# Moving two batches of a quantised FFN into freed buffers and banks, with new orders on all engines

## The chip, the cores and the metric

One Trainium2 chip, eight cores. Each core works on its own four of the 32 batches and holds all weights; the cores exchange nothing. The metric is the device time in microseconds of the slowest core. Each core has the engines PE (TensorE, with PEld for its weight loads), DVE (VectorE), ACT (ScalarE), POOL (GpSimd) and SP (SyncE, which here only issues DMAs). Every engine runs its own list of instructions strictly in the order in which it is written.

## The reference, cut to what matters

For each batch, x is 128 tokens x 1024 and ctx is 128 x 1024:

```
x = x + tanh(g0) * softmax(LN(x) @ ctx.T) @ ctx                        # layer 0 attention
x = x + tanh(g1) * routed low-rank product of LN(x)  (8 heads, rank 16) # layer 0 FFN
Q = LN(x) @ Wq.T + bq;  K = ctx @ Wk.T + bk
x = x + tanh(g2) * softmax(Q @ K.T / 32) @ ctx                          # layer 1 attention
h = bf16(LN(x));  qg, sg = int8 codes and row scale of h*inv_gate;  qu, su = those of h*inv_up
inter = clip(silu(qg @ w_gate.T * sg * s_wgate) * (qu @ w_up.T * su * s_wup), -10, 10)   # 512 wide
qi, si = int8 codes and row scale of bf16(inter)*inv_inter
x = x + tanh(g3) * (qi @ w_down.T * si * s_wdown)                       # layer 1 FFN
```

## The kernel before

The layer 1 scores are computed as LN(x) @ G, where G = Wq.T @ (Wk @ ctx.T + bk) is made ahead. This is the *projection*: 24 chunks of eight units each, `project.0` to `project.191`. Chunks 0 to 7 give K.T (512 tokens wide, three matmuls a unit), chunks 8 to 23 give G (256 tokens wide, three matmuls a unit). The three matmuls come from splitting each fp32 operand into an upper part (ACT rounds it, `weights.N` on ACT, L475) and a lower part (DVE subtracts, `weights.N` on DVE, L791). A chunk of weights (512 KB) is loaded by SP into one of three raw buffers (`w.N`); the first one comes in two halves, `w0.0` and `w0.1`. The transposed context comes as `ctxT.0` to `ctxT.7` (256 KB each), and unit k of chunks 0 and 1 needs `ctxT.k`. The two PSUM banks `kg` take the chunks in turn. ACT copies a finished chunk out (`project.N` on ACT).

The units of the projection are the filling material for PE: the orders in `SCHEDULE`, one string for each engine, weave them between the small dependent steps of the batches. A step `name.b` is that step for batch b. The steps of a batch are `stats1`, `norm1`, `turn1`, `scores0`, `turn_probs0`, `pv0` (layer 0 attention), `stats2` to `lora` (layer 0 FFN), `stats3`, `norm3`, `turn3`, `scores1`, `turn_probs1`, `pv1` (layer 1 attention, which ends with x3 on DVE, L931), and then the layer 1 FFN: `stats4` (DVE mean, ACT square, L537, POOL power), `norm4` (POOL, L410), `codes` (POOL for gate, L419; DVE for up, L948), `scale_g`/`scale_u` (DVE maximum, L939, then ACT rounds, L543 and L547), `turn_u`, `turn_g` (PE transposes, ACT copies), `gate`, `up` (PE products, L749; DVE `gate` L960; ACT tanh, L559; POOL `gate` L424), `silu` (DVE L966, L968 and the clamp L969, then POOL L429), `scale_i`, `turn_inter`, `down` (PE L769, DVE L980, and the addition to x on POOL, L436, or for batch 3 on DVE, L986).

The FFN of a batch works in an SBUF area of 16 KB a partition, `ffn[b]`, and in two PSUM banks, `ffn_bank[b]`. Batch 3 uses the area of batch 0, so `norm4.3`, `codes.3` on POOL and `codes.3` on DVE wait until batch 0 has left the part they write; `codes.3` on POOL waits for batch 0's last addition to x. Batch 2 uses the two banks of batch 0 and batch 3 those of `double[0]`. When the projection has ended, its banks `kg` are used by the layer 1 attention of batch 3 alone.

SP issues loads in the order of its string and blocks on a step whose buffer is not free. POOL issues three loads of FFN weights (`wg`, `wu`, `wd`, 1 MB each).

## Time and profile before

| what | value |
|---|---|
| median of 3 runs | 204.1 us (203.1 to 205.47) |
| profiled execution | 203.2 us, of which 201.4 us is the span of its slowest core (core 2) |
| spans of the 8 cores | 196.6 to 201.4 us |
| PE busy | 177.3 us, 88% |
| DVE busy | 136.3 us, 68% |
| ACT busy | 104.4 us, 52% |
| POOL busy | 62.5 us, 31% |
| DMA | 27.8 MB |

The span runs from a core's first instruction to its last. The profiled execution's time is 1.8 us longer than that span, and 0.9 us below the median.

### The profile page before, as it was taken

Reading aid. Unit: us, or ns where it says so; the run is one execution under the profiler, and the core shown is the slowest. Engines: PE = TensorE matmul, PEld = TensorE weight load, DVE = VectorE, ACT = ScalarE, POOL = GpSimd, SP = SyncE. Lnnn points to the kernel's source line nnn. Section 1 sums busy time; section 2 is a strip of 40 time slices with the busy share of each in tenths; the row PEclk is TensorE's granted clock in tenths of the full one; section 3 lists DMA queues with packets and bytes.
Section 4 is the critical chain, followed back from the end, with each engine's and each line's share of the span. In section 5 each row is a group of like instructions: output and inputs, shape, how many; then the busy total and the mean of one; then the engine's idle time right before and its main releaser. Section 6 shows DMA issues by size and latency. Waiting matters only on the chain.

```text
span 201.4 us, 2997 instructions; the slowest of 8 cores (196.6 to 201.4 us)
## 1 busy us (share of the span) xinstructions
PE 177.3 (88%) x1132; PEld 149.1 (74%) x1132; DVE 136.3 (68%) x249; ACT 104.4 (52%) x185; POOL 62.5 (31%) x68
## 2 busy tenths in 40 slices
PE   0099998999999999999999999999899976969861
PEld 0078887888888889999999999999897833536430
DVE  0488476997959456267444845776846868998865
ACT  2544726657341505574843637438946457485420
POOL 1001154084800000013300003505442259925590
PEclk9999999999999999999999999999999997899998
DMA  5997998580369433426999953896000000200025
GB/s 124 283 324 272 327 307 234 126 286 24 108 79 207 132 107 104 123 85 142 170 255 211 229 199 105 106 231 189 2 0 2 3 0 0 104 0 3 0 107 205
DMA packets 12446, 27.76 MB, mean 138 GB/s; under 512 B 1680, under 2 KB 4752, under 8 KB 12432
## 3 DMA queue, kind: packets, MB, share of 16 engines
q1 hardware_dynamic: 9824, 24.43, 40.3%
q0 software_dynamic: 2608, 3.15, 11.2%
q8 instruction: 9, 0.15, 0.3%
q14 instruction: 5, 0.04, 0.1%
HBM read 28.62 MB, written 2.10 MB: 153 GB/s over the span
## 4 chain that ended last, share of the span: by engine, by line
PE 59%; DVE 10%; DMA 9%; POOL 8%; issue 7%; ACT 5%; SPq 0%; POOLq 0%; DVEq 0%; ACTq 0%
PE kg L612 12%; PE kg L613 12%; PE kg L614 12%; DMA w_raw<-in_w_chunks_dram 9%; PE double L620 5%; PE single L671 4%; PE single L638 3%; DVE w_parts L791 3%; POOL ffn_tiles L424 2%; PE double L712 2%; PE double L749 2%; POOL xs L436 2%; ACT w_parts L475 1%; DVE ffn_tiles L980 1%; POOL ffn_tiles L429 1%
## 5 line engine op out<-in xcount | busy, mean ns | idle before, releaser
L791 DVE TENSOR_TENSOR w_parts<-w_raw,w_parts 128x1024 fp32r<-128x1024 f32 x23 | 29.7, 1291 | 13.6 <-ACT w_parts L475 13.4
L612 PE MATMUL kg<-kT_parts,w_parts 128*128 128x256 f32 x128 | 37.7, 295 | 0.8 <-DVE w_parts L791 0.8
L614 PE MATMUL kg<-kT_parts,w_parts 128*128 128x256 f32 x128 | 36.2, 283 | 0.0
L612 PE MATMUL kg<-ctxT_parts,w_parts 128*128 128x512 f32 x64 | 27.1, 423 | 10.3 <-DVE ctxT_parts L802 10.3
L613 PE MATMUL kg<-kT_parts,w_parts 128*128 128x256 f32 x128 | 36.1, 282 | 0.0
L475 ACT ACTIVATE w_parts<-w_raw 128x1024 fp32r<-128x1024 f32 x23 | 24.3, 1055 | 19.6 <-PE kg L614 13.5
L372 POOL TENSOR_SCALAR var_eps<-var_sum 128x1 f32<-128x1 f32 x12 | 3.5, 294 | 87.6 <-ACT deviations L537 57.0
L613 PE MATMUL kg<-ctxT_parts,w_parts 128*128 128x512 f32 x64 | 25.9, 405 | 0.0
L614 PE MATMUL kg<-ctxT_parts,w_parts 128*128 128x512 f32 x64 | 25.8, 403 | 0.0
L612 PEld LDWEIGHTS kg<-kT_parts,w_parts 128*128 128x128 f32 x128 | 24.4, 191 | 1.2 <-DVE w_parts L791 1.0
L613 PEld LDWEIGHTS kg<-kT_parts,w_parts 128*128 128x128 f32 x128 | 24.5, 191 | 0.2
L614 PEld LDWEIGHTS kg<-kT_parts,w_parts 128*128 128x128 f32 x128 | 24.4, 191 | 0.0
L612 PEld LDWEIGHTS kg<-ctxT_parts,w_parts 128*128 128x128 f32 x64 | 12.6, 196 | 13.1 <-issue 10.3
L939 DVE TENSOR_REDUCE sm<-ffn_tiles 128x1 f32<-128x1024 f32 (+1 forms) x12 | 12.5, 1038 | 5.4 <-POOL ffn_tiles L419 4.1
L614 PEld LDWEIGHTS kg<-ctxT_parts,w_parts 128*128 128x128 f32 x64 | 12.6, 197 | 2.8
L613 PEld LDWEIGHTS kg<-ctxT_parts,w_parts 128*128 128x128 f32 x64 | 12.6, 197 | 2.2
L381 POOL TENSOR_TENSOR ctx_parts<-ctx_raw,ctx_parts 128x1024 fp32r<-128x1024 f32 x4 | 10.9, 2734 | 8.8 <-ACT ctx_parts L468 8.8
L497 ACT ACTIVATE xT<-double 128x512 f32<-128x512 f32 x16 | 8.6, 595 | 5.7 <-PE double L620 5.7
L537 ACT ACTIVATE deviations<-xs,sm 128x1024 bf16<-128x1024 f32 x8 | 9.2, 1147 | 3.9 <-DVE sm L858 3.9
L620 PE MATMUL double<-ident,ffn_tiles 128*128 128x128 f32 x60 | 8.2, 276 | 2.5 <-ACT ffn_tiles L553 1.3
L375 POOL TENSOR_TENSOR rstd<-var_eps,minus_half 128x1 f32<-128x1 f32 x16 | 9.5, 596 | 1.3
L620 PEld LDWEIGHTS double<-ident,ffn_tiles 128*128 128x128 f32 x60 | 6.6, 140 | 4.5 <-ACT ffn_tiles L563 1.7
(155 smaller groups left out, 372.4 us busy)
## 6 DMA issues: line engine op xcount, KB each, us to landing
w_raw<-in_w_chunks_dram SPq DMA_DIRECT2D x23, 512.0 KB, 7.3
ctxT_raw<-in_ctx_T_dram SPq DMA_DIRECT2D x8, 256.0 KB, 9.0
xs<-in_x_dram SPq DMA_DIRECT2D x4, 512.0 KB, 9.1
ctx_raw<-in_ctx_dram SPq DMA_DIRECT2D x4, 512.0 KB, 9.9
out_dram<-xs SPq DMA_DIRECT2D x8, 256.0 KB, 2.0
ctx_raw<-in_w_gate_T_dram POOLq DMA_DIRECT2D x1, 1024.0 KB, 15.1
ctxT_raw<-in_w_down_T_dram POOLq DMA_DIRECT2D x1, 1024.0 KB, 15.5
ctxT_raw<-in_w_up_T_dram POOLq DMA_DIRECT2D x1, 1024.0 KB, 17.7
```

The source lines that it names most:

```text
L375: nc.gpsimd.tensor_tensor(rstd[:, b, n:n + 1], var_eps[:, b, n:n + 1], minus_half[:, :], ALU.pow).then_inc(ln_rstd[n].sem, 1)
L381: nc.gpsimd.tensor_tensor(ctx_parts[b][:, 1, :], ctx_raw[:, b % 2, :], ctx_parts[b][:, 0, :].bitcast(F32), ALU.subtract).then_inc(ctx_lo_d ...
L475: nc.scalar.activation(w_hi[:, i % 2, :, :].rearrange("p k m -> p (k m)"), w_raw[:, i % RAW, :], ACT.Copy).then_inc(w_hi_done.sem, 1)
L497: nc.scalar.activation(xT[:, b % 2, 4 * h:4 * h + 4, :].rearrange("p k t -> p (k t)"), banks(b, h), ACT.Copy).then_inc(copied[name].sem, 1)
L537: nc.scalar.activation(deviations[:, :], xs[:, b, :], ACT.Square, bias=small_neg_mean[n][b], scale=D ** -0.5, accum_out=var_sum[:, b, n:n ...
L612: nc.tensor.matmul(bank, w_hi[:, i % 2, k, :], of_hi, start=(k == 0), stop=False)
L613: nc.tensor.matmul(bank, w_hi[:, i % 2, k, :], of_lo, start=False, stop=False)
L614: ins = nc.tensor.matmul(bank, w_lo[:, i % 2, k, :], of_hi, start=False, stop=(k == KD - 1))
L620: ins = nc.tensor.transpose(bank[:, k * P:(k + 1) * P], src[:, (4 * h + k) * P:(4 * h + k + 1) * P], ident[:, :])
L671: ins = nc.tensor.matmul(single[b % 2][:, 0:HR + H], xT[:, b % 2, k, :], awT[:, k, :], start=(k == 0), stop=(k == KD - 1))
L791: nc.vector.tensor_tensor(w_lo[:, i % 2, :, :].rearrange("p k m -> p (k m)"), w_raw[:, i % RAW, :], w_hi[:, i % 2, :, :].rearrange("p k m ...
L939: link(nc.vector.tensor_reduce(amax, codes, AX_X, ALU.max, apply_absolute_value=True))
```

## The change

- The area of batch 3's FFN is now that of G (`gT`), so the three waits of batch 3 for batch 0 are gone; G is read for the last time by `scores1.3`.
- The banks of batch 2's FFN are now `kg`. Its first transpose waits for x3 of batch 3 and no longer for the scaled output of batch 0.
- The clamp of `inter` moves from DVE to POOL, ahead of POOL's multiplication by the smoothing scale.
- DVE's scaling of the down product is one instruction of 1024 columns for batches 0 and 2 (two of 512 before); POOL's additions for these wait for it as a whole.
- The squares of `stats2` and `stats4` use the plain negative mean; the second small mean of DVE is gone, and POOL's small instruction multiplies by 1/D as well as adding eps.
- `scores1` is split: `first1` has seven of the eight products with G, and needs only the chunks of G it reads; `scores1` has the last one and the bias.
- The order strings of all five engines are new. On SP, `w0.0` is first and `w.1` comes after `ctxT.3`; `x.0` moves behind `ctxT.6`; `ctx.2` goes ahead of `w.4`, `low.0` behind `w.5`. On PE, `gate.0` and `up.0` go before the end of the projection, `down.0` ahead of `pv1.3`, `turn_u.1` behind it, and `up.1` ahead of `gate.1`. On POOL, `codes.3` goes ahead of `down.0`. On DVE, `codes.3` goes ahead of `gate.1`, and `scale_g.1` behind `turn_probs1.3`. On ACT, `scale_g.1` and `turn_u.1` go ahead of `stats4.3`.

```
 SCHEDULE = {
     "sync": """
-w.1 w0.0 ctxT.0 w0.1 ctxT.1 ctxT.2 ctxT.3 x.0 ctxT.4 ctxT.5 ctxT.6 ctxT.7 bias.0 x.1 small.0 w.2 w.3 ctx.0 x.2 ctx.1
-up.0 w.4 low.0 ctx.2 w.5 w.6 x.3 ctx.3 w.7 ...
+w0.0 ctxT.0 w0.1 ctxT.1 ctxT.2 ctxT.3 w.1 ctxT.4 ctxT.5 ctxT.6 x.0 small.0 ctxT.7 bias.0 x.1 x.2 w.2 ctx.0 w.3 ctx.1
+up.0 ctx.2 w.4 w.5 low.0 ctx.3 w.6 w.7 x.3 ...
     "tensor": """
-project.0-2 project.8-11 project.3-5 project.12 turn1.0 project.6-7 project.13-15 scores0.0 project.16-19 turn1.1
-turn_probs0.0 project.20 scores0.1 project.21 pv0.0 project.22-25 turn_probs0.1 project.26-28 pv0.1 project.29-31
+project.0-2 project.8-11 project.3-5 project.12 project.6 turn1.0 project.7 project.13-15 scores0.0 project.16-17
+turn_probs0.0 project.18-19 pv0.0 project.20-26 turn1.1 project.27 scores0.1 project.28-29 turn_probs0.1 project.30-31
...
-project.189-191 gate.0 scores1.2 up.0 turn_probs1.2 scores1.3 pv1.2 turn_u.1 turn_inter.0 turn_probs1.3 pv1.3 down.0
-turn_g.1 gate.1 up.1 turn_u.2 turn_g.2 gate.2 turn_u.3 turn_g.3 up.2 gate.3 turn_inter.1 up.3 down.1 turn_inter.2
+project.164-177 turn_u.0 project.178-180 turn_g.0 project.181-182 turn3.3 gate.0 project.183-185 up.0 project.186-191
+first1.2 scores1.2 first1.3 turn_probs1.2 scores1.3 turn_inter.0 pv1.2 turn_probs1.3 down.0 pv1.3 turn_u.1 turn_g.1
+up.1 gate.1 turn_u.2 turn_g.2 gate.2 turn_u.3 turn_g.3 up.2 gate.3 turn_inter.1 up.3 down.1 turn_inter.2 down.2
...
-        ffn = [ffn_tiles[:, 0, :], ffn_tiles1[:, :], ffn_tiles[:, 1, :], ffn_tiles[:, 0, :]]
-        REUSED = 3
+        ffn = [ffn_tiles[:, 0, :], ffn_tiles1[:, :], ffn_tiles[:, 1, :], gT[:, :, :].rearrange("p k t -> p (k t)")]
...
-                    [double[1][:, h, :] for h in range(NH)], [double[0][:, h, :] for h in range(NH)]]
+                    [kg[:, h, :] for h in range(NH)], [double[0][:, h, :] for h in range(NH)]]
...
             def smooth_inter(b):
+                pool.wait_ge(product_done.sem, product_done.at(b))
+                nc.gpsimd.tensor_scalar(inter[b], gate[b], SWIGLU_LIMIT, -SWIGLU_LIMIT, ALU.min, ALU.max).then_inc(inter_done.sem, 1)
                 pool.wait_ge(inter_done.sem, inter_done.at(b))
...
+            def score_products(b, ks):
+                for k in ks:
+                    pe.wait_ge(gT_done.sem, gT_done.at(KD * (b // 2) + k))
+                    nc.tensor.matmul(att_bank[b][:, 0, 0:P], xT[:, b % 2, k, :], gT[:, k, b * P:(b + 1) * P], start=(k == 0), stop=False)
...
                 elif b == 2:
-                    pe.wait_ge(down_scaled.sem, down_scaled.at(0))
+                    pe.wait_ge(x3_done.sem, x3_done.at(NB - 1))
...
-                link(nc.vector.scalar_tensor_tensor(gate[b], ffn_bank[b][1], scale_u[b], half_tanh[b], ALU.mult, ALU.mult))
-                nc.vector.tensor_scalar(inter[b], gate[b], SWIGLU_LIMIT, -SWIGLU_LIMIT, ALU.min, ALU.max).then_inc(inter_done.sem, 1)
+                nc.vector.scalar_tensor_tensor(gate[b], ffn_bank[b][1], scale_u[b], half_tanh[b], ALU.mult, ALU.mult).then_inc(product_done.sem, 1)
...
             def scale_down(b):
+                if b < NB - 1:
+                    bank = (double[1], None, kg)[b]
+                    if bank is not None:
+                        v.wait_ge(down.sem, down.at(b))
+                        nc.vector.scalar_tensor_tensor(ffn_out[b], bank[:, :, :].rearrange("p h n -> p (h n)"), out_scale[b], swd_bc, ALU.mult,
+                                                       ALU.mult).then_inc(down_scaled.sem, 2)
+                        return
```

## Rows read from the trace of the kernel before

**Rows 1.** Spans and granted clock of two of the eight cores.

```profile
core 1: 199.9 us, clock 1.000
core 2: 201.4 us, clock 0.987
```

**Rows 2.** Busy time by stretch, core 2: PE, PEld, DVE, ACT, POOL, clock, DMA.

```profile
18.00:60.00 42.00, 41.34 (x224) 35.07 (x223) 32.83 (x56) 22.30 (x38) 16.85 (x15) 1.00 0.68 196
```

**Rows 3.** Timeline of ACT on core 2, 5 to 13 us: start, duration, engine, line.

```profile
5.91 1.06 ACT L475 ACTIVATE w_parts<-w_raw 128x1024 fp32r<-128x1024 f32 x1 [3.69 <-DMA w_raw<-in_w_chunks_dram]
8.13 0.63 ACT L453 ACTIVATE w_parts<-w_raw 128x512 fp32r<-128x512 f32 x1 [1.16 <-DMA w_raw<-in_w_chunks_dram]
...
11.94 0.63 ACT L456 ACTIVATE ctxT_parts<-ctxT_raw 128x512 fp32r<-128x512 f32 x1 [0.44 <-DMA ctxT_raw<-in_ctx_T_dram]
```

**Rows 4.** Timeline of PE and DVE on core 2, first 17 us.

```profile
7.00 1.23 DVE L791 TENSOR_TENSOR w_parts<-w_raw,w_parts 128x1024 fp32r<-128x1024 f32 x1 [6.01 <-ACT w_parts L475]
10.33 0.77 PE L612 MATMUL kg<-ctxT_parts,w_parts 128*128 128x512 f32 x1 [10.33 <-DVE ctxT_parts L802]
15.45 0.39 PE L612 MATMUL kg<-ctxT_parts,w_parts 128*128 128x512 f32 x1
```

**Rows 5.** Timeline of PE on core 3 (three rows), then on core 1 (two).

```profile
8.92 0.77 PE L612 MATMUL kg<-ctxT_parts,w_parts 128*128 128x512 f32 x1 [8.92 <-DVE ctxT_parts L802]
10.92 0.80 PE L612 MATMUL kg<-ctxT_parts,w_parts 128*128 128x512 f32 x1 [0.39 <-DVE ctxT_parts L802]
15.62 0.40 PE L614 MATMUL kg<-ctxT_parts,w_parts 128*128 128x512 f32 x1
...
12.13 0.76 PE L612 MATMUL kg<-ctxT_parts,w_parts 128*128 128x512 f32 x1 [12.13 <-DVE ctxT_parts L802]
16.10 0.46 PE L612 MATMUL kg<-ctxT_parts,w_parts 128*128 128x512 f32 x1
```

**Rows 6.** The waits of PE in the dense part, core 2, and a late load.

```profile
31.58 2.05 PE L638 MATMUL single<-ctxT_raw,xT 128*128 128x128 f32 x16 [0.66 <-ACT xT L497]
...
135.53 1.06 ACT L475 ACTIVATE w_parts<-w_raw 128x1024 fp32r<-128x1024 f32 x1 [1.95 <-DMA w_raw<-in_w_chunks_dram]
...
141.95 0.39 PE L612 MATMUL kg<-kT_parts,w_parts 128*128 128x256 f32 x1 [0.78 <-DVE w_parts L791]
```

**Rows 7.** Timeline of DVE on core 2 in the tail.

```profile
163.76 1.28 DVE L931 SCALAR_TENSOR_TENSOR xs<-kg,sm,xs 128x1024 f32<-128x1024 f32 x1 [1.51 <-PE kg L652]
173.20 3.18 DVE L948 TENSOR_TENSOR ffn_tiles<-ffn_tiles,late 128x1024 f32<-128x1024 bf16 x1
179.45 0.69 DVE L966 SCALAR_TENSOR_TENSOR ffn_tiles<-ffn_tiles 128x512 f32<-128x512 f32 x1
180.97 0.43 DVE L969 TENSOR_SCALAR ffn_tiles<-ffn_tiles 128x512 bf16<-128x512 f32 x1
...
184.01 0.69 DVE L966 SCALAR_TENSOR_TENSOR ffn_tiles<-ffn_tiles 128x512 f32<-128x512 f32 x1
...
198.26 0.69 DVE L986 TENSOR_TENSOR xs<-xs,ffn_tiles 128x512 f32<-128x512 f32 x1
```

**Rows 8.** Timeline of POOL on core 2 in the tail.

```profile
168.37 1.20 POOL L410 TENSOR_SCALAR ffn_tiles<-xs,sm,rstd 128x1024 bf16<-128x1024 f32 x1 [0.21 <-POOL rstd L375]
169.53 3.46 POOL L436 TENSOR_TENSOR xs<-xs,ffn_tiles 128x512 f32<-128x512 f32 x2
173.16 2.14 POOL L419 TENSOR_TENSOR ffn_tiles<-ffn_tiles,late 128x1024 f32<-128x1024 bf16 x1 [0.17 <-POOL xs L436]
...
186.03 1.17 POOL L429 TENSOR_TENSOR ffn_tiles<-ffn_tiles,ii_bc 128x512 f32<-128x512 bf16 x1 [2.16 <-DVE ffn_tiles L969]
```

**Rows 9.** Timeline of DVE on core 1 in the tail.

```profile
164.02 1.28 DVE L931 SCALAR_TENSOR_TENSOR xs<-kg,sm,xs 128x1024 f32<-128x1024 f32 x1 [1.52 <-PE kg L652]
...
173.09 1.23 DVE L948 TENSOR_TENSOR ffn_tiles<-ffn_tiles,late 128x1024 f32<-128x1024 bf16 x1
177.90 0.69 DVE L966 SCALAR_TENSOR_TENSOR ffn_tiles<-ffn_tiles 128x512 f32<-128x512 f32 x1
```

129 lines of the change are left out of this document (61 added, 68 removed).

## Prediction

> **What bounds the kernel now.** I read the spans of the cores first. Core 2 is the slowest with 201.4 us, core 1 has 199.9 [rows 1]; the profiled execution took 203.2 us, 1.8 more than the slowest span, and the median of the three runs, 204.1, is 0.9 above it. A change of the longest span is therefore added to 204.1. Runs of this kernel lie 1% apart, so about 1% (2 us) is what a measurement can tell from no change.
>
> The table of stretches then shows two different kernels. From 18 to 140 us PE is full; of the first 42 us of this it is busy for 41.34 [rows 2], and of the rest for all but 0.05. What ends last there is PE itself, and only fewer matmuls, a higher clock or its few waits count. In front of it lies a head, in which PE waits for the first loads: its first matmul is at 10.33 us [rows 4]. Behind it lies the tail, from the addition x3 of batch 3 (start 163.76) to the last instruction of DVE (198.26 + 0.69), 35.2 us long [rows 7]. There PE has gaps and a chain through DVE and POOL decides. I take head, dense part and tail one by one, for core 2 and for core 1, because the slowest core can be another one afterwards.
>
> **The head.** The issues on SP are 0.4 to 0.8 us apart and earlier than the data, so what counts is how many bytes are ahead of a load. On core 2 the first 0.5 MB (`w.1`) is there at 5.91 us, 0.75 MB (`w0.0`) at 8.13, and 2.0 MB (`ctxT.3`) at 11.94, each a start for which ACT waited for the DMA [rows 3]. After the change the first 0.5 MB are `w0.0` and `ctxT.0`. With 0.63 of ACT [rows 3] and about 0.7 of DVE PE starts near 7.3, 3 us earlier. That is not 3 us gained, for two reasons. Unit 1 needs `ctxT.1`, which now ends the first 1.0 MB, as `ctxT.0` did before: unit 1 starts near 10.3. And `project.8`, the fourth unit in PE's order in both versions, needs `w.1`, which is now behind 1.5 MB and ends 2.0 MB: 11.94, plus 1.06 of ACT and 1.23 of DVE and 0.1 between them [rows 3, 4], gives 14.3. Before, it came after three units of 1.28 us each and a first start-up of 0.3, at 14.5. So at this unit 0.2 us is gained, and PE has waited 1.4 us right ahead of it (10.3 + 2 x 1.28 = 12.9).
>
> The second term is the clock. A matmul of 512 columns takes 0.43 us from start to start at the low level, 1.2 GHz, and 0.23 at the high one, 2.4 GHz. The rise came at about 15.2 us on core 2, 4.9 after the first matmul [rows 4], on core 1 at 16.1, 4.0 after it, and on core 3, where PE had a wait of 0.39 in its second unit, only at 15.6, 6.7 after the first [rows 5]. On the eight cores it is 3.8 to 5.2 without a wait. I take it that a wait of 1.4 us starts this anew, as core 3 suggests: the rise then comes 3.8 (the lowest, taken) to 5.2 us after 14.3. At the low level PE loses 1 - 0.23/0.43 = 0.46 of the time. Core 2: low for 3.8 us behind `project.8` where it was 0.7, so 3.1 x 0.46 = +1.4, less the 0.2, gives +1.2 (with 5.2: +1.9). Core 1 started at 12.13 [rows 5], late; its 2.0 MB were there by 13.2 at the latest, so `project.8` at 15.6 where it was 16.0: 3.6 x 0.46 - 0.4 = +1.3. If the clock is high by then, the head is -0.2 to -0.5 instead; this is the first rival. The Trainium skill (TensorE: Matmul & The Clock Gate, "What's actually happening") says that the default state is throttled, that activity releases it, and that the budget is one of time and not of a number of matmuls. Read that way, the early unit at 7.3 counts for the release, and the sum would be the rival's.
>
> Loads that move back cost nothing that I can find. `x.0` ends 3.25 MB, about 1.25 MB behind the 11.94, some 4 us later at the rate of these rows (1.25 MB in 3.8 us); `turn1.0` is then wanted at about 20. `ctx.2` blocks SP until batch 0's lower context is made, and `w.4`, `w.5` and `low.0` are queued behind it: `w.4` leaves near 28 rather than 15.5, lands some 7 later (the median of these loads) and is wanted by PE near 43. If that cover went, each us would be lost one for one.
>
> **The dense part.** PE's own work here does not change except that `gate.0` and `up.0` come before the end of the projection and `down.0` ahead of `pv1.3`, while `turn_u.1` goes behind. Two waits are found [rows 6]: 0.66 us ahead of `scores0.1`, for ACT's copies of `turn1.1`, and on core 2 0.78 at `project.176`, for the lower part of a weight chunk whose load came late (ACT waited 1.95 for the one before). The first is on seven of the eight cores, core 1 too. `turn1.1` now has nothing but `project.27` behind it, but `weights.3` is no longer ahead of its copies on ACT; I take the wait as gone (-0.66; bound 0). The second depends on the third 1 MB load of POOL, issued between those of the last chunks; it now follows `stats3.3`, some 3 us earlier, and PE has `turn_g.0`, `turn3.3` and `gate.0` as cover later on. Core 2 -0.78 (bound 0), core 1 has no such wait. From the end of the projection to x3 of batch 3 it was 13.35 us with `gate.0`, two scores, `up.0`, two pv and `turn_u.1` in it. Now the same stretch has 3.5 us (gate, up) ahead, then 1.6 + 0.4 + 1.6 + 0.5 for the scores, 0.5 for `turn_inter.0`, 2 x 1.4 for pv, 1.8 for `down.0` and some 0.4 of waits, since `down.0` covers the copies that PE waited for: 13.1. So -0.25. New short covers could cost as much as they save; they are in the range, +2 at most for four places of half a us.
>
> **The tail**, in us from the start of x3 of batch 3. Before, POOL ran batch 0's two additions (3.46) ahead of `codes.3` [rows 8]; DVE's `codes.3` then met POOL's at 173.20 and took 3.18 us [rows 7], where it took 1.23 on core 1 [rows 9], which got there first. The two engines excluded one another. The Trainium skill (SBUF - State Buffer, "Who interferes with whom") says that a DVE instruction with two SBUF inputs contends with a GpSimd one that reads SBUF; the trace agrees with 3.18 against 1.23, and only the order decides. So `silu.1` started at 15.7 on core 2 and at 13.9 on core 1 [rows 7, 9]. After, ACT has `scale_g.1` and `turn_u.1` ahead of the square of batch 3, which ends at 3.9 instead of 2.8; but POOL is busy with `codes.2` until 4.0 anyway. It makes batch 3's bf16 input by 6.3 (1.20), waits for DVE's `codes.2` until 7.3, has `codes.3` from 7.3 to 9.4 (2.14) [rows 8]. DVE takes `codes.3` at 9.4 to 10.5, then `gate.1` to 11.2, and the two scales of batch 3 (1.5 each) to 14.2, where `silu.1` starts. Behind `codes.3` POOL has the additions to 12.8 and batch 1's gate multiplication to 14.0: just in time. So 14.2 on every core: 1.5 earlier than core 2, 0.3 later than core 1. A low clock of PE in the gate products (3.5 us instead of 1.74) is covered now, since `gate.1` is asked for only at 10.5.
>
> From there a loop decides: DVE's silu, POOL's smoothing, POOL's gate multiplication, DVE's next silu. It took 4.56 us a batch (179.45 to 184.01, and the same from there on) [rows 7]. The clamp leaves DVE (0.43) [rows 7] and enters POOL. Its price there is not in the trace. The nearest row is POOL's tensor_scalar of 1024 columns, 1.20, so 0.65 for 512; bounds are 0.43 and the 1.17 of a two-input instruction of 512 columns [rows 8]. I take 0.65, as it is the same form. With 0.1 for its own wait, the loop gets 0.16 to 0.3 longer for each of three batches, together +0.5 (bounds 0 and +2.1). The Trainium skill (GPSIMD Engine Reference, introduction) calls elementwise work roughly twice as fast on the Vector engine; as an estimate by that the clamp would be 2 x 0.43 = 0.86 and the sum 0.6 higher. The merged down scaling saves 0.1 twice, beside PE. Tail: core 2 -1.5 + 0.5 = -1.0; core 1 +0.3 + 0.5 = +0.8. That batch 3 has G's room thus removes a wait worth 3.5 us on POOL, of which DVE's own queue gives back most.
>
> **Sum.** Core 2: 201.4 + 1.2 - 0.66 - 0.78 - 0.25 - 1.0 = 199.9. Core 1: 199.9 + 1.3 - 0.66 - 0.25 + 0.8 = 201.1. The slowest span goes from 201.4 to 201.1, -0.3, and the slowest core is another one. 204.1 - 0.3 = 203.8.
>
> **Rivals.** First, the clock is high when `project.8` starts, or `w.1` is there without a wait of PE: then core 1 is 199.9 - 0.4 - 0.66 - 0.25 + 0.8 = 199.4 and the time 204.1 - 2.0 = 202.1. For it: PE has three units of work before the wait. Against it: core 3. Second, slower: POOL becomes the bound of the tail. Its place is the loop of silu; if the clamp costs 1.17, that is 0.52 more for each of three batches, +1.6, and 205.4. It decides from about 0.75 us for the clamp, where the time passes 204.1. For it: POOL's two instructions of some 1.2 each are already as much of the loop as DVE's three; against: the one-input row. Third, the dense part gets new waits where the new order has one or two units of cover (between `turn1.1` and `scores0.1`, `turn_u.0` and `turn_g.0`, `turn_probs1.0` and `pv1.0`, `turn_low.2` and `lora.2`): 203.8 + 2.0 = 205.8. That batch 3's new room does nothing at all (POOL's `codes.3` not earlier) would leave core 2 at 200.9, still under core 1, and the time at 203.8.
>
> **Chances.** Forecast 0.45, first rival 0.27, second 0.14, third 0.14. The bounds move each by some 1.5 us. The range must reach below the first rival (202.1, less 1.1 for a tail that is better than worked out) and above the third by its neighbours: 201.0 to 206.1. Faster by over 1% (under 202.1): half of the first rival and a sixth of the rest that the bounds take down, 0.29. Slower by over 1% (over 206.1): a third of the second and third rivals and a little of the forecast, 0.16. Same: 0.55.
>
> **What the new profile would show.** First matmul near 7.3 us; a wait of PE of 1 to 2 us ahead of the first matmul of chunk 1, released by DVE's lower weights; 0.43 us a matmul until 18 us or later. If matmuls are at 0.23 by 15 us, the first rival holds. No wait of 0.66 ahead of `scores0.1`, none at `project.176`. In the tail: `codes.3` on POOL ends near 9.4 and `silu.1` starts near 14.2 after x3 of batch 3, the clamp takes 0.65, the loop 4.7 to 4.9, and from x3 to the last DVE instruction it is 34.2 us on every core. I am wrong if `w.1` lands well ahead of 2.0 MB's time, or if DVE's `codes.3` loses to POOL's additions.

## The result and the profile after

The changed kernel takes 205.35 us (median of 20 runs), the kernel before, run beside it, 202.0 us (median of 20). The ratio is 1.0152, 95% interval [1.0121, 1.0183]: slower by 1.5%, small but clear of no change. This ratio and all below leave out executions that lie over 1.5% above the fastest of their kernel, or in which one die was slower at a lower clock; four of the 20 of the changed kernel, at 207.3 to 207.7 us with single cores at 205.4 to 205.9, are of the first kind, so that 1.5% is rather too low than too high. 205.35 lies in the range that the prediction gave in us, but that range was built on 204.1; with 202.0 as the base the forecast of -0.3 us would have been 201.7, and what happened is +3.3.

The profiled execution took 205.12 us, its slowest core 203.3. The first view is that of the spans and clocks of the cores, to be read beside [rows 1].

```profile
core 1: 200.2 us, clock 0.989
core 2: 203.3 us, clock 0.981
```

Core 2 has the lowest clock and is 1.9 us longer than before, where the sum had it 1.5 shorter (199.9); core 1 is 0.3 longer, where the sum had 1.2 (201.1). The slowest core is still core 2. TensorE, timeline, first on core 0 and then on core 2, shows the head (start, duration, and in brackets the idle time before and who ended it).

```profile
8.15 0.77 PE L606 MATMUL kg<-ctxT_parts,w_parts 128*128 128x512 f32 x1 [8.15 <-DVE ctxT_parts L804]
...
13.85 0.50 PE L606 MATMUL kg<-ctxT_parts,w_parts 128*128 128x512 f32 x1 [1.41 <-DVE w_parts L793]
14.18 0.39 PE L607 MATMUL kg<-ctxT_parts,w_parts 128*128 128x512 f32 x1
...
13.70 0.80 PE L606 MATMUL kg<-ctxT_parts,w_parts 128*128 128x512 f32 x1 [0.66 <-DVE w_parts L793]
...
18.07 0.40 PE L607 MATMUL kg<-ctxT_parts,w_parts 128*128 128x512 f32 x1
```

The first matmul is at 8.15 us on core 0 and at 8.79 on core 2, where it was at 10.33 before [rows 4], and PE then waits ahead of `project.8` for `w.1`, 1.41 us on core 0 and 0.66 on core 2. Behind that wait the two cores differ: core 0 is at the high clock at once (0.23 us from start to start), core 2 only at 18.07. ScalarE on core 2 confirms that a load comes when the bytes ahead of it have come: `w0.0` at 4.98 and `w.1` at 11.33, where [rows 3] had `w.1` at 5.91 and the 2.0 MB at 11.94.

```profile
4.98 0.63 ACT L452 ACTIVATE w_parts<-w_raw 128x512 fp32r<-128x512 f32 x1 [2.76 <-DMA w_raw<-in_w_chunks_dram]
...
11.33 1.06 ACT L474 ACTIVATE w_parts<-w_raw 128x1024 fp32r<-128x1024 f32 x1 [0.79 <-DMA w_raw<-in_w_chunks_dram]
...
37.13 1.06 ACT L474 ACTIVATE w_parts<-w_raw 128x1024 fp32r<-128x1024 f32 x1 [4.99 <-DMA w_raw<-in_w_chunks_dram]
38.10 1.06 ACT L496 ACTIVATE xT<-double 128x512 f32<-128x512 f32 x2
```

The last two rows are `weights.4` and the copies of `turn1.1` behind it. ACT waited 4.99 us for `w.4`, and the product that needs those copies waited in turn; it is the first row of TensorE's timeline on core 2 here, against the 0.66 of [rows 6]. The next three rows are the tail on core 2 (`up.1`, `turn_u.2`, `gate.2`), the last two that on core 1 (`up.1`, `turn_u.2`).

```profile
38.73 2.05 PE L632 MATMUL single<-ctxT_raw,xT 128*128 128x128 f32 x16 [0.67 <-ACT xT L496]
...
168.53 1.90 PE L751 MATMUL single<-ctxT_raw,ffn_tiles 128*128 128x512 bf16 x8 [1.43 <-ACT ffn_tiles L547]
...
174.20 1.20 PE L614 MATMUL kg<-ident,ffn_tiles 128*128 128x128 f32 x8 [2.04 <-ACT ffn_tiles L541]
...
178.63 3.19 PE L751 MATMUL kg<-ctx_raw,ffn_tiles 128*128 128x512 bf16 x7 [1.09 <-ACT ffn_tiles L547]
...
167.89 3.21 PE L751 MATMUL single<-ctxT_raw,ffn_tiles 128*128 128x512 bf16 x8 [1.43 <-ACT ffn_tiles L547]
...
173.55 1.06 PE L614 MATMUL kg<-ident,ffn_tiles 128*128 128x128 f32 x8 [0.35 <-ACT ffn_tiles L541]
```

On core 2 the seven recorded products of `gate.2` (the trace lacks one of the eight) take 3.19 us, 0.43 from start to start, where eight take 1.90 at the high clock. The clock fell at 175.0 us, within `turn_u.2` and behind a gap of 2.04 us. On core 1 it had fallen six us earlier, `up.1` took 3.21, and by `turn_u.2` it was high again. The granted clock by stretch (the column behind the busy times of the five engines) says the same of core 2: 0.58 from 174 to 180 us.

```profile
168.00:174.00 6.00, 3.63 (x16) 1.49 (x16) 5.83 (x8) 2.72 (x3) 5.65 (x5) 1.00 0.00 0
174.00:180.00 6.00, 4.50 (x20) 3.10 (x22) 5.08 (x10) 4.24 (x8) 3.90 (x3) 0.58 0.23 87
```

VectorE in the tail of core 2, then of core 1, answers [rows 7] and [rows 9].

```profile
164.07 1.26 DVE L931 SCALAR_TENSOR_TENSOR xs<-kg,sm,xs 128x1024 f32<-128x1024 f32 x1
...
172.79 1.52 DVE L945 TENSOR_TENSOR gT<-gT,late 128x1024 f32<-128x1024 bf16 x1
...
178.73 0.69 DVE L963 SCALAR_TENSOR_TENSOR ffn_tiles<-ffn_tiles 128x512 f32<-128x512 f32 x1 [0.74 <-ACT ffn_tiles L553]
...
181.87 0.75 DVE L957 SCALAR_TENSOR_TENSOR ffn_tiles<-kg,sm,late 128x512 f32<-128x512 f32 x1 [1.66 <-PE kg L751]
...
185.47 0.69 DVE L963 SCALAR_TENSOR_TENSOR ffn_tiles<-ffn_tiles 128x512 f32<-128x512 f32 x1 [1.75 <-ACT ffn_tiles L553]
...
200.19 0.69 DVE L989 TENSOR_TENSOR xs<-xs,gT 128x512 f32<-128x512 f32 x1
...
163.43 1.26 DVE L931 SCALAR_TENSOR_TENSOR xs<-kg,sm,xs 128x1024 f32<-128x1024 f32 x1
...
177.37 0.69 DVE L963 SCALAR_TENSOR_TENSOR ffn_tiles<-ffn_tiles 128x512 f32<-128x512 f32 x1
...
182.30 0.69 DVE L963 SCALAR_TENSOR_TENSOR ffn_tiles<-ffn_tiles 128x512 f32<-128x512 f32 x1 [0.28 <-ACT ffn_tiles L553]
...
187.08 0.69 DVE L963 SCALAR_TENSOR_TENSOR gT<-gT 128x512 f32<-128x512 f32 x1
...
197.02 0.69 DVE L989 TENSOR_TENSOR xs<-xs,gT 128x512 f32<-128x512 f32 x1
```

From x3 of batch 3 to the end of the last addition core 1 needs 34.3 us (197.71 - 163.43), core 2 36.8. The 2.5 between them is made of three waits of DVE that go back to slow products: 0.74 ahead of `silu.1`, 1.66 ahead of `gate.2`, and 1.75 ahead of `silu.2`, where core 1 waits 0.28. That is 3.9 more, and core 1 has a wait of 1.32 for POOL behind its `silu.1` that core 2 has not, which leaves 2.55. GpSimd on core 2 stands against [rows 8]: the input of batch 3, its codes, the additions of batch 0, and the new clamp.

```profile
168.97 1.19 POOL L410 TENSOR_SCALAR gT<-xs,sm,rstd 128x1024 bf16<-128x1024 f32 x1 [0.18 <-POOL rstd L378]
170.24 2.98 POOL L416 TENSOR_TENSOR gT<-gT,late 128x1024 f32<-128x1024 bf16 x1
173.19 3.48 POOL L435 TENSOR_TENSOR xs<-xs,ffn_tiles 128x512 f32<-128x512 f32 x2
...
180.29 0.61 POOL L425 TENSOR_SCALAR ffn_tiles<-ffn_tiles 128x512 bf16<-128x512 f32 x1 [2.40 <-DVE ffn_tiles L965]
```

### The profile page after: what moved, and what is told of

Same layout as the page of the kernel before. It is cut to its first block, busy times and chain, and to the rows that moved or that the text cites. A ratio compares the mean times of both kernels' runs of the same rounds, so it can differ in the third digit from the quotient of the medians.

```text
span 203.3 us, 2982 instructions; the slowest of 8 cores (197.6 to 203.3 us)
## 1 busy us (share of the span) xinstructions
PE 179.9 (88%) x1128; PEld 151.1 (74%) x1132; DVE 131.3 (65%) x235; ACT 104.3 (51%) x185; POOL 65.4 (32%) x72
## 4 chain that ended last, share of the span: by engine, by line
PE 62%; DVE 9%; POOL 8%; DMA 7%; ACT 6%; issue 5%; SPq 1%; POOLq 0%; ACTq 0%
PE kg L606 12%; PE kg L608 12%; PE kg L607 11%; DMA w_raw<-in_w_chunks_dram 7%; PE double L614 4%; PE single L665 4%; PE single L632 3%; DVE w_parts L793 3%; ACT w_parts L474 2%; PE double L697 2%; PE double L751 2%; POOL ffn_tiles L410 2%; PE kg L751 2%; DVE sm L939 2%; PE double L644 1%
## 5 line engine op out<-in xcount | busy, mean ns | idle before, releaser
L793 DVE TENSOR_TENSOR w_parts<-w_raw,w_parts 128x1024 fp32r<-128x1024 f32 x23 | 30.9, 1343 | 12.0 <-ACT w_parts L474 12.0
L606 PE MATMUL kg<-ctxT_parts,w_parts 128*128 128x512 f32 x64 | 28.0, 438 | 9.5 <-DVE ctxT_parts L804 8.8
L474 ACT ACTIVATE w_parts<-w_raw 128x1024 fp32r<-128x1024 f32 x23 | 24.2, 1054 | 14.9 <-PE kg L608 9.0
L608 PE MATMUL kg<-ctxT_parts,w_parts 128*128 128x512 f32 x64 | 26.5, 414 | 0.0
L607 PE MATMUL kg<-ctxT_parts,w_parts 128*128 128x512 f32 x64 | 26.4, 412 | 0.0
L606 PEld LDWEIGHTS kg<-kT_parts,w_parts 128*128 128x128 f32 x128 | 24.5, 191 | 0.7 <-DVE w_parts L793 0.2
L607 PEld LDWEIGHTS kg<-kT_parts,w_parts 128*128 128x128 f32 x128 | 24.4, 191 | 0.2
L608 PEld LDWEIGHTS kg<-kT_parts,w_parts 128*128 128x128 f32 x128 | 24.4, 190 | 0.0
L606 PEld LDWEIGHTS kg<-ctxT_parts,w_parts 128*128 128x128 f32 x64 | 12.9, 202 | 13.0 <-issue 8.8
L375 POOL TENSOR_SCALAR var_eps<-var_sum 128x1 f32<-128x1 f32 x8 | 1.5, 189 | 53.1 <-ACT deviations L531 53.0
L531 ACT ACTIVATE deviations<-xs,sm 128x1024 bf16<-128x1024 f32 x12 | 13.7, 1144 | 6.0 <-DVE sm L859 6.0
L608 PEld LDWEIGHTS kg<-ctxT_parts,w_parts 128*128 128x128 f32 x64 | 12.9, 201 | 2.9
L607 PEld LDWEIGHTS kg<-ctxT_parts,w_parts 128*128 128x128 f32 x64 | 13.1, 204 | 2.2
L384 POOL TENSOR_TENSOR ctx_parts<-ctx_raw,ctx_parts 128x1024 fp32r<-128x1024 f32 x4 | 11.9, 2978 | 7.6 <-ACT ctx_parts L467 7.6
L496 ACT ACTIVATE xT<-double 128x512 f32<-128x512 f32 x16 | 8.7, 598 | 10.2 <-PE double L614 10.2
L371 POOL TENSOR_SCALAR var_eps<-mv 128x1 f32<-128x1 f32 x4 | 0.9, 224 | 34.2 <-DVE mv L853 34.1
L939 DVE TENSOR_REDUCE sm<-ffn_tiles 128x1 f32<-128x1024 f32 (+1 forms) x9 | 9.3, 1038 | 2.2 <-POOL ffn_tiles L416 1.2
L489 ACT ACTIVATE gT<-kg 128x256 f32<-128x256 f32 x16 | 6.0, 375 | 7.1 <-PE kg L608 7.1
## 6 DMA issues: line engine op xcount, KB each, us to landing
ctx_raw<-in_w_gate_T_dram POOLq DMA_DIRECT2D x1, 1024.0 KB, 16.6
ctxT_raw<-in_w_down_T_dram POOLq DMA_DIRECT2D x1, 1024.0 KB, 16.6
```

What stands on the lines that cost most here:

```text
L384: nc.gpsimd.tensor_tensor(ctx_parts[b][:, 1, :], ctx_raw[:, b % 2, :], ctx_parts[b][:, 0, :].bitcast(F32), ALU.subtract).then_inc(ctx_lo_d ...
L474: nc.scalar.activation(w_hi[:, i % 2, :, :].rearrange("p k m -> p (k m)"), w_raw[:, i % RAW, :], ACT.Copy).then_inc(w_hi_done.sem, 1)
L496: nc.scalar.activation(xT[:, b % 2, 4 * h:4 * h + 4, :].rearrange("p k t -> p (k t)"), banks(b, h), ACT.Copy).then_inc(copied[name].sem, 1)
L531: nc.scalar.activation(deviations[:, :], xs[:, b, :], ACT.Square, bias=neg_mean[n][b], accum_out=var_sum[:, b, n:n + 1]).then_inc(ln_var[n ...
L606: nc.tensor.matmul(bank, w_hi[:, i % 2, k, :], of_hi, start=(k == 0), stop=False)
L607: nc.tensor.matmul(bank, w_hi[:, i % 2, k, :], of_lo, start=False, stop=False)
```

## Experiments

Each was timed against the kernel before on the same chip; the chips differ between groups of experiments (a0 and e1 to e3; b0 and e4 to e10; e11 to e13; e14 and e15), so kernels of different groups are compared only through their ratios to the kernel before. "Tail" is the time from the start of x3 of batch 3 to the last instruction of DVE, on each of the eight cores of the profiled execution; "mean of the spans" is over the eight cores and the executions that count for the ratio, 198.3 to 198.6 us for the kernel before.

**a0, b0: both kernels as they are**, for the noise.

> The changed kernel as it is, beside the three others on one chip. All theories: 1.5% over the kernel before (1.012 to 1.018), slowest span near 203, mean of the eight spans near 200.5; from x3 of batch 3 to the last DVE instruction 34.3 us on most cores and about 36.8 on one or two whose clock falls in the gap of PE ahead of turn_u.2.

> The kernel before as it is, for a second profile of it. All theories: ratio 1; mean of the eight spans near 198.4 and slowest near 200.6; no wait of PE near 38 us, tail from x3 of batch 3 of 33.4 on most cores, 33.9 or 35.2 on those whose clock is low at 169 us.

a0: 205.8 us, ratio 1.016 [1.010, 1.022], mean of the spans 201.1, slowest on the average 204.0. b0: 202.0 us, 1.0015 [0.998, 1.005], mean 198.4, slowest 200.25. So a step of half a point between two kernels is at the edge of what can be told. The tails of b0 are 33.4 on five cores, 33.9 on one and 35.2 on two; in the profile of before it is 33.4 on four, 33.8 to 33.9 on two and 35.2 on two. Those of a0 are 34.3 on four cores, 35.3 and 35.5 on two, and 36.8 and 36.9 on two: the slow tail of core 2 is no accident of one core. And a0 has the wait of `weights.4` again, longer (core 2, PE and ACT):

```profile
40.08 2.05 PE L632 MATMUL single<-ctxT_raw,xT 128*128 128x128 f32 x16 [1.35 <-ACT xT L496]
...
38.48 1.06 ACT L474 ACTIVATE w_parts<-w_raw 128x1024 fp32r<-128x1024 f32 x1 [5.70 <-DMA w_raw<-in_w_chunks_dram]
```

**e4: `w.4` ahead of `ctx.2` again**, on the changed kernel.

```
-up.0 ctx.2 w.4 w.5 low.0 ...
+up.0 w.4 ctx.2 w.5 low.0 ...
```

> The changed kernel with w.4 issued ahead of ctx.2 again. Load theory: on SP w.4 waits behind ctx.2, ACT waits up to 6 us for it and has the copies of turn1.1 queued behind, so PE waits 0.2 to 1.6 us at scores0.1 on some cores. Without it no wait of PE between 36 and 41 us on any core; x3 of batch 3 0.4 to 0.8 earlier in the mean, time 0.4 to 1.2 lower. Rival (the wait is for the late head and moves elsewhere): x3 of batch 3 unchanged within 0.3.

Measured: 203.7 us, 1.0069 [1.0029, 1.011], mean of the spans 200.0. x3 of batch 3 starts at 162.2 on the average (163.0 and 163.3 in the two profiles of the changed kernel). ACT on core 2:

```profile
33.72 1.06 ACT L474 ACTIVATE w_parts<-w_raw 128x1024 fp32r<-128x1024 f32 x1 [2.61 <-PE kg L608]
36.14 1.09 ACT L496 ACTIVATE xT<-double 128x512 f32<-128x512 f32 x2 [1.36 <-PE double L614]
```

`weights.4` now waits for PE and not for a load, and the copies of `turn1.1` wait for the transposes and not for the queue. In the profiles of the changed kernel all sixteen cores have the wait for DMA, 2.96 to 5.95 us, and on seven of them it reaches PE with 0.19 to 1.62. Six of e4's eight tails are at 35.4 to 36.9, worse than a0's, and it is faster all the same: the two costs are separate. Not all of the earlier x3 is the load, though. `scores0.0` lies ahead of the wait and starts 0.5 us earlier in e4's profile too (24.5 against 24.9 and 25.1). From `scores0.0` to x3 of batch 3 it is 137.5 to 137.8 us on the average in the four profiles with this swap alone or with tail changes (e4, e12, e14, e15), and 137.9 to 138.3 in the five that have the load late under the new head (after, a0, e1, e3, e7): the late load costs a core 0.5 us in the mean, and up to 1.6 in one wait. (e13 has 138.1, with waits of its own behind `scores0.0`.)

**e5: the same swap alone, on the kernel before.**

```
-up.0 w.4 low.0 ctx.2 w.5 ...
+up.0 ctx.2 w.4 low.0 w.5 ...
```

> The kernel before with ctx.2 issued ahead of w.4, the same step alone in the other direction. Load theory: ACT waits for w.4 at weights.4; there it has the split of lora_up and turn_probs0.1 behind, so PE waits ahead of pv0.1 or turn_probs0.1 on some cores; time 0.3 to 1.5 above the kernel before. Rival: PE's own order there has enough units, no change.

Measured: 202.0 us, 0.9997 [0.996, 1.003]. On core 2 ACT asks for `w.4` later and waits for PE's bank, not for the load:

```profile
34.79 1.06 ACT L475 ACTIVATE w_parts<-w_raw 128x1024 fp32r<-128x1024 f32 x1 [2.65 <-PE kg L614]
```

On core 1 alone the load ends ACT's wait, which is 3.23 us there. The kernel before has `turn1.1` ahead of `weights.4` in ACT's order. The swap is harmless there, against what was expected; it costs only together with ACT's new order, in which the copies that PE needs are queued behind the late load.

**e1: the clamp back on DVE**, on the changed kernel (and POOL's instruction gone).

```
- nc.vector.scalar_tensor_tensor(gate[b], ffn_bank[b][1], scale_u[b], half_tanh[b], ALU.mult, ALU.mult).then_inc(product_done.sem, 1)
+ link(nc.vector.scalar_tensor_tensor(gate[b], ffn_bank[b][1], scale_u[b], half_tanh[b], ALU.mult, ALU.mult))
+ nc.vector.tensor_scalar(inter[b], gate[b], SWIGLU_LIMIT, -SWIGLU_LIMIT, ALU.min, ALU.max).then_inc(inter_done.sem, 1)
```

> The changed kernel with the clamp back on DVE. Clamp theory: the loop of silu shrinks from 4.8 to 4.6 us, the last stretch by the same, so every core's tail is 33.5 to 33.8 instead of 34.3 and the time is 0.5 to 0.8 us lower. Rival (POOL has slack, another wait ends last in the loop): tail unchanged within 0.2. Neither removes the slow core: a tail of over 36 still turns up.

Measured: 205.2 us, 1.0119 [1.0067, 1.017]. From `silu.1` to `silu.2` to `silu.3` the loop is 4.92 and 4.55 us (4.92 and 4.78 with the clamp on POOL), and the shortest tails are 33.86 instead of 34.3. Three cores have 34.9 to 36.4. So the clamp costs 0.44 us on each core, in the second loop and behind it.

The first loop doesn't get shorter with it. It is 4.92 in every kernel with the new orders, with the clamp on either engine, and 4.56 in the kernel before. In it DVE waits 0.28 us for ACT's tanh of `gate.2` (0.52 in e14, where the clamp is on DVE). ACT, on core 1 of the changed kernel and then on core 1 of the kernel before:

```profile
180.60 1.08 ACT L547 ACTIVATE gT<-double 128x512 bf16<-128x512 f32 x2 [0.32 <-PE double L614]
181.57 0.63 ACT L553 ACTIVATE ffn_tiles<-ffn_tiles 128x512 f32<-128x512 f32 x1
...
180.53 0.63 ACT L559 ACTIVATE ffn_tiles<-ffn_tiles 128x512 f32<-128x512 f32 x1
```

The new order of ACT has the tanh (second row, and third) behind the copies of `turn_g.3`, the old one ahead of them. With 4.92 against 4.56 this is 0.36 of the 0.45 us by which e1's shortest tail still lies over the 33.4 of the kernel before. It is read from the rows; no run has put these two steps back.

**e6: the clamp on POOL**, on the kernel before.

```
...
- nc.vector.tensor_scalar(inter[b], gate[b], SWIGLU_LIMIT, -SWIGLU_LIMIT, ALU.min, ALU.max).then_inc(inter_done.sem, 1)
+ pool.wait_ge(product_done.sem, product_done.at(b))
+ nc.gpsimd.tensor_scalar(inter[b], gate[b], SWIGLU_LIMIT, -SWIGLU_LIMIT, ALU.min, ALU.max).then_inc(inter_done.sem, 1)
```

> The kernel before with the clamp on POOL, alone. Clamp theory: 0.61 us on POOL and 0.1 for its wait against 0.43 on DVE, three times in the loop of silu: tail 33.4 becomes 34.0, time 0.4 to 0.7 higher. Rival (slack in the loop): within 0.2.

Measured: 203.3 us, 1.0062 [1.002, 1.0105]: slower by 1.25 us, with an interval from 0.4 to 2.1. The loop is 4.80 (4.56 before), each of three times, the shortest tail 34.1 (33.4), the longest 36.4.

**e3: one filler in the gap ahead of `turn_u.2`**, on the changed kernel. A filler here is a 512-column bf16 product into a bank that is overwritten later; no one reads it.

```
-up.1 gate.1 turn_u.2 ...
+up.1 gate.1 fill.8 turn_u.2 ...
```

> The changed kernel with eight additional matmuls of 512 columns on PE between gate.1 and turn_u.2, written to a bank that nobody reads, so that PE is busy in its gap of 2.0 us. Clock theory: no core has its clock low after 172 us, no tail of over 35, the slowest span falls by 1 to 2.5 us and the mean by 0.3 to 0.6. Rival (the gap is only a symptom, the late core is late for another reason): slowest span and time within 0.3 of the changed kernel, or later by what the eight matmuls take.

Measured: 204.6 us, 1.0125 [1.007, 1.018]. Tails of 34.3 on three cores, but 36.1 to 36.4 on four and 34.9 on one. On the four the clock had fallen ahead of the filler, at 167 to 169 us; the eight fillers then ran slowly and held `turn_u.2` up, `silu.1` came 1.1 us later, and the clock fell a second time 32 us after x3. In the changed kernel a fall at that place is free, as on core 1 (tail 34.3); the fillers of one gap give it a price.

**e7: fillers in all four gaps**, on the changed kernel.

```
-... turn_inter.0 pv1.2 turn_probs1.3 down.0 pv1.3 turn_u.1 turn_g.1
-up.1 gate.1 turn_u.2 ...
+... turn_inter.0 pv1.2 turn_probs1.3 down.0 pv1.3 fill.2 turn_u.1 fill.1 turn_g.1 fill.6
+up.1 gate.1 fill.8 turn_u.2 ...
```

> The changed kernel with additional matmuls of 512 columns, unread, in all four gaps of PE between x3 of batch 3 and turn_u.2: 2, 1, 6 and 8 of them. Clock theory: with all gaps filled the clock never falls in the tail, tail 34.3 on every core, mean span 0.8 to 1.3 lower than the changed kernel's, ratio to before 1.008 to 1.012. Rival (the fall is not set by these gaps, or the fillers delay the products as eight of them alone did on four cores): tails of 36 stay.

Measured: 204.3 us, 1.0095 [1.005, 1.014], mean of the spans 200.1. Seven tails are 34.3 and one 34.7. That shows the cause of the slow tails: the same instructions, with PE kept busy, are not held up there.

**e9: fillers in the gaps of the tail of the kernel before.**

```
-turn_g.1 gate.1 up.1 turn_u.2 ...
+fill.7 turn_g.1 fill.2 gate.1 up.1 fill.3 turn_u.2 ...
```

> The kernel before with unread matmuls of 512 columns in its gaps of PE after x3 of batch 3: 7 ahead of turn_g.1, 2 ahead of gate.1, 3 ahead of turn_u.2. Clock theory: no tail of 33.9 or 35.2 any more, all 33.4, slowest span 0.3 to 1.0 lower, ratio 0.995 to 0.999. Rival: fillers get in the way, ratio 1.000 or more.

Measured: 201.6 us, 0.9967 [0.993, 1.0004], all tails 33.4. The low clock costs the kernel before a little too: up to 1.8 us in the tail of two to four cores of a profile.

**e2: the old head of the load order**, on the changed kernel (with `weights.1` first on ACT and DVE).

```
-w0.0 ctxT.0 w0.1 ctxT.1 ctxT.2 ctxT.3 w.1 ctxT.4 ctxT.5 ctxT.6 x.0 small.0 ctxT.7 bias.0 x.1 x.2 w.2 ctx.0 w.3 ctx.1
+w.1 w0.0 ctxT.0 w0.1 ctxT.1 ctxT.2 ctxT.3 x.0 ctxT.4 ctxT.5 ctxT.6 ctxT.7 bias.0 x.1 small.0 w.2 w.3 ctx.0 x.2 ctx.1
```

> The changed kernel with the first twenty loads in the old order (w.1 first) and weights.1 first on ACT and DVE. Head theory (PE's wait ahead of chunk 1 delays the rise of the clock): first matmul 2 us later, no wait ahead of chunk 1, rise at 14 to 16 us instead of up to 20, x3 of batch 3 earlier by 0.8 to 1.3 us in the mean, time 0.8 to 1.3 us lower. Rival (bytes decide alone): x3 of batch 3 within 0.3 of the changed kernel.

Measured: 204.6 us, 1.0106 [1.007, 1.014], half a point under a0, which the intervals don't separate. `scores0.0` starts at 24.9 us on the average, as in the changed kernel (24.9 and 25.1), where the kernel before has 24.3 to 24.4; one core of e2 is at 27.6. The price of the new head alone is not settled by this, because the edit brings a wait of its own. With SP's old order the load of `small.0` is behind `x.1` again, while ACT and DVE still have `small.0` ahead of the copies and the normalising of batch 0. On all eight cores ACT waits 1.4 to 4.7 us for it, and on four PE then waits 0.42 to 2.52 ahead of `turn1.0`.

**e8: three things undone at once** (`w.4` first, old head, clamp on DVE).

> The changed kernel with three things undone together: w.4 ahead of ctx.2, the old first loads, the clamp on DVE. If the three costs add, it takes 0.9 + 0.5 + 0.4 points from the 1.6% and ends within 0.5% of the kernel before; what is left is the clock in the tail. If they are one cost seen three times, it stays 0.7% or more above.

Measured: 205.2 us, 1.010 [1.0035, 1.017]. A gain down to within 0.5% was expected. Four tails are still at 35.0 to 36.5. And the wait of e2 is here too: on six cores PE waits 0.24 to 3.44 us ahead of `turn1.0`. ACT on core 3, ahead of a PE wait of 3.44:

```profile
23.40 0.21 ACT L457 ACTIVATE gates<-gates 128x4 f32<-128x4 f32 x1 [4.09 <-DMA br_bc<-in_router_b_dram]
```

So neither e2 nor e8 is the changed kernel with the old head alone, and e8 left open whether the rest was the clock of the tail.

**e14, e12, e15: the same sum in steps.** All three have `w.4` ahead of `ctx.2` and keep the new head. e14 has the clamp on DVE, e15 the four fillers of e7, e12 both.

> The changed kernel with three things taken from it: w.4 is issued ahead of ctx.2 again, the clamp is back on VectorE, and 2, 1, 6 and 8 unread 512-column products stand in the four gaps of TensorE ahead of turn_u.1, turn_g.1, gate.1 and turn_u.2 (extra products that no one reads; they keep the engine busy there). The new head of the load order stays. Theory that the costs are separate and add up (swap of w.4 0.9 point of the ratio, clamp 0.4 to 0.6, clock of the tail 0.5, head 0.2 to 0.5 left): ratio to before 1.002 to 1.005, mean of the eight spans 198.6 to 199.2, every tail from x3.3 to the end 33.8 to 33.9 us. Rival, that something else in the new orders of the dense stretch costs most of what was left with three parts undone (1.010): ratio 1.007 to 1.010, mean of the spans above 199.7, with the tails at 33.9 all the same, so x3.3 later than 163 us.

> The changed kernel with w.4 ahead of ctx.2 and the clamp on VectorE, without the unread products (e12 less its fillers). If the low clock in the tail's new gaps is what the fillers took away, the tail is 33.9 us on some cores and 35 to 36.5 on the others, the clock falls between 166 and 174 us there, the spans have a mean of 199.2 to 199.8 and a slowest of 201.3 to 202.3, and the ratio to before is 1.004 to 1.009. Rival, that the fillers are worth nothing and w.4 and the clamp explain all of it: ratio within 0.2 point of e12 (0.996 to 1.000).

> The changed kernel with w.4 ahead of ctx.2 and the unread products in the four gaps; the clamp stays on GpSimd (e12 but for the clamp). If the clamp costs its 0.41 to 0.45 us of the tail alone: tails 34.3 us on every core, mean of the spans 199.3, ratio 1.000 to 1.002. Rival, that it costs more than the loop shows (three batches and the DMA out behind them, as the 1.25 us in the kernel before): ratio 1.003 to 1.006.

| kernel | median us | ratio | mean of the spans |
|---|---|---|---|
| a0, as it is | 205.8 | 1.016 [1.010, 1.022] | 201.1 |
| e4, `w.4` first | 203.7 | 1.0069 [1.003, 1.011] | 200.0 |
| e14, `w.4` first and the clamp on DVE | 203.8 | 1.004 [1.0004, 1.008] | 199.6 |
| e15, `w.4` first and the fillers | 203.3 | 1.0056 [1.002, 1.009] | 199.55 |
| e12, all three | 201.7 | 0.9978 [0.9955, 1.000] | 198.85 |

e12 wins the whole loss back, a little more than expected. It has fillers in its tail, as e9 has on the kernel before (0.9967), and the two don't differ. Its tails are 33.84 to 33.88 on all eight cores. The steps from e14 and e15 to e12 lie between two chips and rest on the ratios. The granted clock on core 0 is high all through:

```profile
168.00:174.00 6.00, 4.92 (x29) 2.79 (x27) 5.83 (x10) 3.00 (x5) 6.00 (x4) 1.00 0.11 43
174.00:180.00 6.00, 5.18 (x31) 3.27 (x33) 4.63 (x12) 5.68 (x10) 3.27 (x3) 1.00 0.13 47
```

In e15 seven tails are 34.3, and one, on core 0, is 35.3. There the clock fell at 192.3 us, in the waits between the last products (TensorE, then the stretches):

```profile
187.77 1.90 PE L771 MATMUL kg<-ctxT_raw,ffn_tiles 128*128 128x512 bf16 x8 [0.69 <-ACT ffn_tiles L561]
190.73 0.66 PE L614 MATMUL double<-ident,gT 128*128 128x128 f32 x4 [1.06 <-ACT gT L557]
192.33 3.19 PE L771 MATMUL double<-ctxT_raw,gT 128*128 128x512 bf16 x7 [0.94 <-ACT gT L561]
```

```profile
188.00:194.00 6.00, 4.00 (x16) 1.70 (x16) 2.74 (x7) 1.32 (x2) 5.74 (x5) 0.85 0.30 112
```

**e13, e10, e11: the clock in the head.** 28 unread products of 128 columns stand ahead of `project.0`: in e13 on e12, in e10 on the kernel before, in e11 on the kernel before with e9's fillers.

```
-project.0-2 ...
+warm.28 project.0-2 ...
```

> The kernel of e12 with 28 unread 128-column products on ident ahead of project.0 as well (extra products that no one reads), so that the granted clock is high when the projection begins. Theory that the head's loss in the changed kernel is the clock that rises late on about half of the cores: units at 0.23 us from the start on every core, the mean start of scores0.0 at 23.5 to 23.8 us instead of 24.9, ratio to before 0.990 to 0.995. Rival, that the head is bound by its bytes by then and the clock there is covered: scores0.0 at 24.5 or later, ratio as in e12 within 0.3 point.

> The kernel before with 28 unread matmuls of 128 columns ahead of the first unit, while the first loads are on their way. Clock theory of the head: the first units run at 0.23 us a matmul instead of 0.43 from the start, so the projection is ahead by up to 2 us at scores0.0, less what the loads then set: time 0.8 to 2 us lower. Rival (the loads and their splitting bound the head, not PE): first units wait for ctxT, time within 0.4.

> The kernel before with both fillers: 28 unread 128-column products on ident ahead of project.0, and 7, 2 and 3 unread 512-column products in the gaps ahead of turn_g.1, gate.1 and turn_u.2. Theory that the two gains add up (1.0 point alone for the head, 0.3 for the tail): ratio 0.985 to 0.989, mean of the spans 196.4 to 196.9, tails 33.4 on every core. Rival, that the slowest core is set by waits on DMA in the dense stretch once the clock is high: ratio 0.989 to 0.992, no better than the head's alone.

Measured: e10 200.5 us, 0.9896 [0.985, 0.9945]; e11 201.2 us, 0.9918 [0.9885, 0.995]; e13 201.8 us, 0.996 [0.9935, 0.999]. TensorE on core 5 of e11, whose first unit before ran at 0.43 us from start to start until 15.29 us:

```profile
1.52 8.06 PE L780 MATMUL kg<-ident 128*128 128x128 f32 x56 [1.52 <-POOL ident L364]
9.34 0.48 PE L612 MATMUL kg<-ctxT_parts,w_parts 128*128 128x512 f32 x1
9.65 0.39 PE L613 MATMUL kg<-ctxT_parts,w_parts 128*128 128x512 f32 x1
```

On the kernel before this is worth 1.0 and 0.8%. The tail fillers add nothing that can be told (the rival of e11). These two beat both kernels most clearly; e13's interval also ends below 1. On the new head it is worth 0.2 point, which is nothing shown: in e13 all cores still wait 0.65 to 1.9 us ahead of `project.8`, because `w.1` is there and split only at 13.2 to 13.9, and new waits of up to 1.6 us follow at 21 to 28 us. The new head is bound by the order in which its bytes come.

## Why the prediction was wrong

The forecast was a cancelling of gains and losses. The parts of it, in its order:

**The base.** The sum was built on the one profiled execution, 201.4 for the slowest core, and on three runs with a median of 204.1. Twenty runs gave 202.0, and the slowest span is 200.2 to 200.6 on the average. Core 2's tail of 35.2, from which the sum took 1.0 us, is that of one of two cores on which the clock fell at a bad time, and not the kernel's own. Its slow `gate` products held DVE up for 0.26 us, so that DVE's `codes.3` came 0.04 us behind POOL's and took 3.18 (DVE, core 2); on core 1 it was ahead of POOL's by 0.32 (POOL, core 1). The order decided, as the prediction says, but the clock had decided the order.

```profile
172.53 0.75 DVE L960 SCALAR_TENSOR_TENSOR ffn_tiles<-single,sm,late 128x512 f32<-128x512 f32 x1 [0.26 <-PE single L749]
...
173.41 2.93 POOL L419 TENSOR_TENSOR ffn_tiles<-ffn_tiles,late 128x1024 f32<-128x1024 bf16 x1 [0.17 <-POOL xs L436]
```

The kernel's own tail is 33.4, and against that the predicted 34.2 is a loss of 0.8 on every core. The sum did see this, for core 1 (+0.8), but for core 2 it booked a gain that most executions cannot have.

**The head** came out near what was worked: PE's wait ahead of `project.8` is there on all cores (1.4 predicted; 0.60 to 1.85, and 0.66 on core 2, where the first matmul came at 8.79 and not at 7.3), and `project.8` comes at 13.4 to 13.9 us (14.3 predicted). The clock of core 2 rose 4.4 us after `project.8`, and its `scores0.0` is 1.0 us later than before (+1.2 predicted).

In the nine profiles that have the new head without the unread products ahead of it, 34 of the 72 cores had the high clock by 14.7 us, as the first rival has it, and 38 from 16.6 on, with none between. But nine of the 34 lost it again: each had waited 1.7 to 2.3 us ahead of `project.8`, the clock fell at 14.0 to 15.7 us, and it came back at 17.4 to 19.1. For good it is high by 14.7 on 25 cores and from 16.6 on 47, mean 16.5. The kernel before has all cores from 12 to 17 us in one heap, mean 14.9 (before, b0, e5); the new orders with the old head (e2, e8) have 12.8 to 16.4. So the forecast held on two thirds of the cores and the rival on one, and the slowest of eight meets the former nearly always.

The Trainium skill (TensorE: Matmul & The Clock Gate, "What's actually happening") says that the number of slow matmuls at the start varies from run to run of one kernel, and puts the start-up's cost under 1% of a typical kernel's span. The trace agrees with the first by these two heaps; e10's 1.0% [0.55, 1.5] is at the edge of the second.

**"Loads that move back cost nothing that I can find"** failed. The landing was right (28 + 7 = 35 predicted; ACT has the chunk at 33.3 to 38.5). Wrong was who wants it. I asked when PE needs the chunk (43 us), and not what stands behind the conversion of it in ACT's order. ACT was ready for it at 30 to 33, waited up to 5.95 us, and the copies of `turn1.1` waited behind it. This also kept the wait ahead of `scores0.1` that the sum took as gone (0.67 on core 2, up to 1.62 in a0). Undone (e4), it gives back 0.9 point of the ratio against a0, with intervals that overlap by 0.1 point, and 0.8 against the first measurement, with intervals that don't; in the profiles it is 0.5 us a core in the mean.

**The dense part** was otherwise as worked. From 45 us to the end of the projection the timeline shows no wait of PE on any core, so the 0.78 of [rows 6] is gone, and from the last unit of the projection to x3 of batch 3 it is 9.6 us on core 2, as predicted (13.1 - 3.5).

**The tail, "34.2 us on every core"**, has the largest miss: on core 2 the span is 3.4 us over the sum, and 2.6 of it are the tail (+1.6 where -1.0 was booked).

POOL's codes end at 9.15 (9.4), `silu.1` starts at 13.94 on core 1 (14.2), and 34.3 is the tail of seven cores (34.2). The number agrees partly by luck. Against core 1 of the kernel before, +0.3 was booked for `silu.1`, which is 0.06 later, and +0.5 for the clamp, which costs 0.44; the other 0.36 is ACT's tanh behind `turn_g.3`, which the sum had not.

The step that failed is that the replay went along DVE and POOL and not along PE. There it leaves gaps of 0.62, 0.46, 1.43 and 2.04 us, 4.5 us within 11; the kernel before has three there, of 1.81, 0.74 and 0.96 (core 1). "A low clock of PE in the gate products is covered now" holds for a fall at 168 us, as on core 1 (3.21 us for `up.1`, tail 34.3). It doesn't hold for a fall at 175, which hits `turn_g.2`, `gate.2` and `up.2`, for which DVE waits at once: 2.5 us on core 2.

In the seven profiles of kernels with these gaps open (two as changed, e1, e2, e4, e8, e14) 26 of 56 tails are more than 0.3 us over the shortest, by up to 2.7. The place of the fall explains them: on 18 cores it is 4.4 to 4.9 us after x3 of batch 3, and all their tails are the shortest of their kernel; on 25 it is 10.2 to 12.0 us after x3, and all are long; on 12 there is none within 33 us, and the tail is the shortest again. The last one has it at 30.5 us (e2, tail 35.4; see the clamp). In three profiles in the order of the kernel before (before, b0, e5) it is 9 of 24, by up to 1.8. Fillers remove it in e7, e9 and e12.

**The clamp** was sized right in itself (0.61 us, 0.65 predicted; loop 4.78 where 4.7 to 4.9 was predicted) but may have a larger effect on the time than its own 0.5 us. The shortest tail gets 0.44 longer on the new orders (+0.5 predicted) and 0.7 on the old ones, where no tanh covers the first loop. By the ratios it is 0.6 us from e14 to e4, 0.8 from e1 to a0, 1.25 on the kernel before (e6), and 1.6 from e12 to e15, where the intervals don't meet (1.0056 [1.002, 1.009] and 0.9978 [0.9955, 1.000]). One mechanism for more than the tail shows is in e15: the loop's additional time is idle time of PE, and on one core the clock falls in the last products.

On the new orders PE waits 1.06 us ahead of `turn_inter.3` with the clamp on POOL and 0.58 with it on DVE. A fall 30 to 33 us after x3 is found on 12 of the 64 cores in the eight profiles with the clamp on POOL, and on none of the 88 cores in the eleven with it on DVE. On five of the 12 it is the only fall in the tail, which is 0.4 to 1.2 us over the shortest. That this accounts for all of the difference isn't shown.

The Trainium skill (GPSIMD Engine Reference, introduction) has elementwise work roughly twice as fast on the Vector engine. The traces disagree for this clamp, with 0.61 us on POOL against 0.43 on DVE, a factor of 1.4.

**The rivals.** The second (POOL as the bound, from 0.75 us for the clamp) did not occur, nor did the third in the places that it named except ahead of `scores0.1`. Where its wait did occur, cover in PE's units was not the reason, but ACT's queue.

**What stays open**: the size of each of the three costs within half a point, since the time is the slowest of eight cores and they do not add up in it; and the price of the new head, which no run isolates. In the profiles x3 of batch 3 is later by 0.7 us and the tail longer by 1.0 on the average (after and a0 against before, b0 and e5), 1.7 together. The 0.7 is there already at `scores0.0` (25.0 against 24.3), and from there to x3 both kernels take 138.2 us, so in the profiles the head is what costs outside the tail, and the late load has used up what the dense part gained. The mean of the spans rose by 2.7 in the timed executions (a0 against b0; with 200.8 in the first measurement it would be 2.4). That is 0.7 to 1.0 more than in the profiled ones, of which there are five, and it was not located.

## What to carry to other kernels

When a load is moved back, look up the instruction that consumes it, and price what is queued behind that instruction on its engine, not when the final user needs the data. When a chain through other engines is replayed, replay PE's idle time too: gaps of one or two us that cost nothing themselves can come before a fall of the clock, and the fall costs where it hits products that nothing covers. A few unread products in them, or ahead of the first real one, are a cheap test and here also a gain; all gaps must be filled, as e3 shows. When the order of one engine is put back as a test, look whether the others still wait for their steps in the new order: `small.0` spoilt e2 and e8 in this way. And with eight cores whose clocks fall at different places, take the kernel's own time from the cores that are undisturbed, from more than one execution, before a difference of 1% is forecast.

## What the runs showed of the hardware

With waits of 0.5 to 2.3 us within the first units the first rise of the clock falls into two heaps, up to 14.7 us and from 16.6 us on, with the same instructions ahead of it, and a clock that has risen can fall again behind such a wait (nine of 34 cores, waits of 1.7 to 2.3 us). What decides between the heaps is not shown. Idle time alone doesn't decide a fall: in the kernel before both cores have gaps of 1.81 and 0.74 us ahead of `gate.1` (TensorE, core 1, then core 2), and its eight products take 1.90 us on the one and 3.49 on the other.

```profile
167.46 1.06 PE L620 MATMUL single<-ident,ffn_tiles 128*128 128x128 f32 x8 [1.81 <-ACT ffn_tiles L553]
169.27 1.90 PE L749 MATMUL single<-ctx_raw,ffn_tiles 128*128 128x512 bf16 x8 [0.74 <-ACT ffn_tiles L553]
...
167.20 1.06 PE L620 MATMUL single<-ident,ffn_tiles 128*128 128x128 f32 x8 [1.81 <-ACT ffn_tiles L553]
169.01 3.49 PE L749 MATMUL single<-ctx_raw,ffn_tiles 128*128 128x512 bf16 x8 [0.74 <-ACT ffn_tiles L553]
```

Unread work before the first data (e11: 28 products, 56 matmuls in the trace, 8.06 us) brings the first real units to 0.31 and then 0.23 us from start to start, where it was 0.43. And a clock that falls in the last 10 us costs too: where the eight products of one `down` take 1.90 us at the high level, the seven recorded ones of another took 3.19 at the low one (e15, core 0).
